# Zero stores inside the counting stage, and a carry that writes merged rows, in a graph network kernel

## The edit

The zero stores are issued by the sync queue within the block of the counting stage. The edge stage of the max layer runs a second, reversed scan over each group, so that every row, not only the last of a segment, holds the segment's maximum in its tile. The carry also loads the first row of each tile, shifts its scanned rows by one tile (the column before), merges the two, and stores the merged row for each tile behind the edges in `part`. A node whose segment crosses tiles has an index there, so `node_results` gathers one row for a node; it loads all its indices once.

```diff
-def zero_heads(pr, zeros, buffers):
-...
-            act.wait_ge(made.sem, made.at(1))
-...
-                    act.dma_start(flat[j], zeros[:, 0:flat.shape[2]]).then_inc(done.sem, 16)
+def zero_buffers(zeros, buffers):
+    for buf in buffers:
+...
+            yield flat[j], zeros[:, 0:flat.shape[2]]
 def count_nodes(pr, C, zeros, buffers):
+            @block.sync
+            def _(sp):
+                sp.wait_ge(zeros_made.sem, 1)
+                n = 0
+                for rows, source in zero_buffers(zeros, buffers):
+                    sp.dma_start(rows, source).then_inc(zeros_written.sem, 16)
+                    n += 16
+                sp.wait_ge(zeros_written.sem, n)
             @block.vector
             def _(v):
                 v.memset(zero[:, :], 0.0).then_inc(zr.sem, 1)
+                v.memset(zeros[:, :], 0.0).then_inc(zeros_made.sem, 1)
...
 def mlp_edges(pr, C, table, heads, part, be2, We2):
-                    v.tensor_tensor_scan(top[:, :], slots["fk"][k][:, :, :].rearrange("p j e -> p (j e)"), msgT_ps[:, :],
+                    fk = slots["fk"][k]
+                    ch.link(v.tensor_tensor_scan(rise[:, :], fk[:, 0:HALF], msgT_ps[:, :], -BIG, ALU.add, ALU.max))
+                    v.tensor_tensor_scan(top[:, ::-1], fk[:, 1:HALF + 1][:, ::-1], rise[:, ::-1],
                                          -BIG, ALU.add, ALU.max).then_inc(c["peaked"].sem, 1)
...
 def carry(pr, C, kind, part, keep, H=0):
+                sp.dma_start(h_rows[:, :, :], view[:, :, 0, :]).then_inc(ld.sem, 16)
...
+                if kind == "sum":
+                    ch.link(v.tensor_tensor(h_rows[:, :, :], h_rows[:, :, :], back[:, :, :], ALU.add))
+                elif kind == "sum_max":
+                    ch.link(v.tensor_tensor(h_rows[:, :, 0:D], h_rows[:, :, 0:D], back[:, :, 0:D], ALU.add))
+                    ch.link(v.tensor_tensor(h_rows[:, :, D:W], h_rows[:, :, D:W], back[:, :, D:W], ALU.max))
+                else:
+                    own, old, both = h_rows[:, :, W:W + H], back[:, :, W + D:W + D + H], peak2[:, :, 2, :]
+                    ch.link(v.tensor_tensor(both, own, old, ALU.max))
+                    ch.link(v.tensor_tensor(peak2[:, :, 0, :], own, both, ALU.subtract))
+                    ch.link(v.tensor_tensor(peak2[:, :, 1, :], old, both, ALU.subtract))
+                    marks["exp2"] = ch.n
+                    v.wait_ge(ex.sem, ex.at(3))
+                    for q, rows in enumerate((h_rows, back)):
+...
+                    ch.link(v.tensor_tensor(h_rows[:, :, 0:W], h_rows[:, :, 0:W], back[:, :, 0:W], ALU.add))
...
-                act.dma_start(carry_dram.rearrange("(b r) w -> r b w", r=RB), back[:, :, :]).then_inc(st.sem, 16)
+                act.dma_start(part[NE:NE + ET, :].rearrange("(b r) w -> r b w", r=RB), h_rows[:, :, :]).then_inc(st.sem, 16)
...
 def node_results(pr, C, kind, part, ix, has, result, H=0, eps=0.0):
+                sp.dma_start(index_all[:, :], ix[1]).then_inc(ld.sem, 16)
...
-                        for q, (rows, src) in enumerate(((own[k], part), (old[k], carry_dram))):
-                            for t in range(NG):
-                                gp.indirect_dma_start(rows[:, t, :], None, src,
-...
+                        for t in range(NG):
+                            gp.indirect_dma_start(own[k][:, t, :], None, part,
+                                                  bass.IndirectOffsetOnAxis(ap=index[k][:, t:t + 1], axis=0)).then_inc(got[k].sem, 16)
...
+                def set_out(g, k):
+                    v.tensor_copy(index[k][:, :], index_all[:, bass.ds(NG * g, NG)]).then_inc(placed.sem, 1)
...
+                    if not soft:
+                        ch.link(v.tensor_tensor(result[:, tiles, :], o[:, :, :], over(has, W), ALU.mult))
+                    else:
+                        ch.link(v.tensor_scalar(scale[:, :, :], o[:, :, D:W], eps, None, ALU.add))
+                        ch.link(v.reciprocal(scale[:, :, :], scale[:, :, :]))
+                        ch.link(v.tensor_tensor(scale[:, :, :], scale[:, :, :], over(has, H), ALU.mult))
+...
+                        finish(i, k)
+                        set_out(2 * i + (k + 2), k)
```

More of the change, by code:

```diff
@@ L108, in _ @@
             gp.wait_ge(s.sem, 7)
-def zero_heads(pr, zeros, buffers):
[L114 to L122, removed]
-            act.wait_ge(made.sem, made.at(1))
[L124 to L131, removed]
-                    act.dma_start(flat[j], zeros[:, 0:flat.shape[2]]).then_inc(done.sem, 16)
[L133 to L142, removed]
+def zero_buffers(zeros, buffers):
+    for buf in buffers:
+        w = buf.shape[1]
+        q = -(-w * (NE // P) // zeros.shape[1])
+        while (NE // P) % q:
+            q += 1
+        flat = buf.rearrange("(q p r) w -> q p (r w)", p=P, q=q)
+        for j in range(q):
+            yield flat[j], zeros[:, 0:flat.shape[2]]
 def block_at(b):
@@ L249, in count_nodes @@
             "hist_zero", "hist_onehot", "hist_used", "hist_summed", "hist_copied", "hist_dve"))
+        zeros_made, zeros_written = pr.count("zeros_made"), pr.count("zeros_written")
         digits = ((C.lo_d, C.hi_d), (C.lo_s, C.hi_s))
         with nc.Block() as block:
+            @block.sync
[6 more added lines that the diff above has]
+                sp.wait_ge(zeros_written.sem, n)
             @block.vector
@@ L547, in node_bounds @@
         n = [pr.sb(f"nb_i{j}", [P, NT], I32, ctx) for j in range(4)]
-        out_i = [pr.sb(f"nb_out{j}", [P, NT], I32, ctx) for j in range(6)]
+        out_i = [pr.sb(f"nb_out{j}", [P, NT], I32, ctx) for j in range(4)]
         dv, st = pr.count("bounds_dve"), pr.count("bounds_stored")
@@ L568, in _ @@
                     ch.link(v.tensor_tensor(spans[:, :], spans[:, :], has[:, :], ALU.mult))
-                    ch.link(v.tensor_scalar(f[1][:, :], f[1][:, :], -1.0, 0.0, ALU.add, ALU.max))
-                    ch.link(v.tensor_copy(out_i[3 * j + 2][:, :], f[1][:, :]))
+                    ch.link(v.tensor_tensor(f[1][:, :], f[1][:, :], f[0][:, :], ALU.subtract))
+                    ch.link(v.tensor_scalar(f[1][:, :], f[1][:, :], float(NE), None, ALU.add))
+                    ch.link(v.tensor_tensor(f[1][:, :], f[1][:, :], spans[:, :], ALU.mult))
+                    ch.link(v.tensor_tensor(f[1][:, :], f[1][:, :], f[0][:, :], ALU.add))
+                    ch.link(v.tensor_copy(out_i[2 * j + 1][:, :], f[1][:, :]))
                     ch.link(v.tensor_scalar(f[3][:, :], has[:, :], -float(NE), float(NE), ALU.mult, ALU.add))
                     ch.link(v.tensor_tensor(f[3][:, :], f[3][:, :], start[:, :], ALU.add))
-                    ch.link(v.tensor_copy(out_i[3 * j][:, :], f[3][:, :]))
+                    ch.link(v.tensor_copy(out_i[2 * j][:, :], f[3][:, :]))
             @block.sync
             def _(sp):
-                sp.wait_ge(dv.sem, 32)
+                sp.wait_ge(dv.sem, 38)
                 for j, rows in enumerate((C.ix_dst, C.ix_src)):
-                    for q in range(3):
-                        sp.dma_start(rows[q], out_i[3 * j + q][:, :]).then_inc(st.sem, 16)
-                sp.wait_ge(st.sem, 96)
+                    for q in range(2):
+                        sp.dma_start(rows[q], out_i[2 * j + q][:, :]).then_inc(st.sem, 16)
+                sp.wait_ge(st.sem, 64)
 def tile_starts(pr, C, order):
@@ L1495, in fk_of @@
             return lambda g: view[bass.ds(g, 1), par, :, 0:P].to_broadcast([D, G // 2, P])
+        HALF = G // 2 * P
+        half = lambda a, q: a[q * D:(q + 1) * D, 0:HALF].rearrange("p (j e) -> p j e", e=P)
         loads = common_loads(C.src_col_i, C.dst_col) + [
             ("heads", [P, G, H2], F32, [(whole3, tile_rows(heads))]),
-            ("fk", [P, G // 2, P], F32, [(lambda a: a[0:D, :, :], fk_of(0)), (lambda a: a[D:P, :, :], fk_of(1))]),
+            ("fk", [P, HALF + 1], F32, [(lambda a: half(a, 0), fk_of(0)), (lambda a: half(a, 1), fk_of(1))]),
         ]
@@ L1537, in compare @@
                         .then_inc(c["same"].sem, 1)
+                for k in range(S):
+                    ins = v.memset(slots["fk"][k][:, HALF:HALF + 1], -BIG)
+                ins.then_inc(c["ends"].sem, 1)
+                v.wait_ge(c["ends"].sem, c["ends"].at(1))
                 v.wait_ge(c["edge_w"].sem, c["edge_w"].at(32))
@@ L1687, in gcn_edges, with carry @@
             c[n].passed(NGRP)
-def carry(pr, C, kind, part, carry_dram, keep, H=0):
+def carry(pr, C, kind, part, keep, H=0):
     nc = pr.nc
@@ L1698, in carry @@
         t_rows = pr.sb("c_rows", [RB, NB, W + H], F32, ctx)
+        h_rows = pr.sb("c_heads", [RB, NB, W + H], F32, ctx)
         wide = pr.sb("c_wide", [RB, NB, W], F32, ctx)
-        n = [pr.sb(f"c_buf{j}", [P, ET], F32, ctx) for j in range(6 if soft else 3)]
+        n = [pr.sb(f"c_buf{j}", [P, ET + 1], F32, ctx) for j in range(6 if soft else 3)]
         back = pr.sb("c_back", [RB, NB, 2 * W if soft else W], F32, ctx)
+        peak2 = pr.sb("c_peak2", [RB, NB, 3, max(H, 1)], F32, ctx)
```

(123 more changed lines are left out.)

86 lines of the change are left out of this document (25 added, 61 removed).

## The program it belongs to

```python
edge_index = jnp.stack([src, dst])
h = jnp.maximum(_layernorm(x), 0.0)
x = x + L0(h, edge_index)        # attention with 8 heads: segment softmax and sum over src
h = jnp.maximum(_layernorm(x), 0.0)
x = x + L1(h, src, dst)          # gated messages: segment_sum and segment_max over dst, then a node MLP
h = jnp.maximum(_layernorm(x), 0.0)
x = x + L2(h, edge_index, ea)    # two attention layers with edge features, softmax over dst
h = jnp.maximum(_layernorm(x), 0.0)
x = x + L3(h, edge_index)        # sum over dst, scaled by the degrees
```

## Baseline

| what | value |
|---|---|
| time, median of 3 runs | 15,398.93 us (15,397.17 to 15,412.63) |
| profiled execution, own time / span | 15,399.66 us / 15,397.6 us |
| busy: PE, DVE, ACT, POOL | 62%, 46%, 15%, 66% |
| counting products, 3136 of them (L286) | from 261.49 us, 567.32 us |
| DMA share, 44 to 258 us | 0.99, at 418 GB/s |
| DMA share, 258 to 830 us | 0.08, at 34 GB/s |
| first carry: load of last rows / store of carry rows | issued at 4646.64 / 4687.12 us |
| edge stage of the max layer, 5190 to 7380 us | 2190 us, DMA share 0.72, granted clock 0.80 |
| its scan (L1561), 196 of them | 1.220 us each (median) |

### Profiler output for the unedited kernel

The page is one execution under the profiler, slowest core; times in us unless marked ns, Lnnn a source line. Parts: engine busy times, 40 slices in busy tenths (PEclk is TensorE's granted clock), DMA queues, the critical chain, the costliest instruction groups (busy, mean ns, idle before and its releaser), DMA issues. The chain is left out here.

```text
span 15397.6 us, 219406 instructions
## 1 busy us (share of the span) xinstructions
PE 9598.3 (62%) x68328; PEld 8583.9 (56%) x68328; DVE 7052.0 (46%) x11156; ACT 2237.0 (15%) x4844; POOL 10146.3 (66%) x11165
## 2 busy tenths in 40 slices
PE   3937999965550666666167888835888871555551
PEld 2827888855550555665146777724777761445450
DVE  3735555547773355555224555532555553111111
ACT  0002222223330111111011111101111110000000
POOL 0047777766665677777517777766777764677776
PEclk9999999976665688888556777755777775555555
DMA  7012222235541677777215555523555551222221
GB/s 296 0 38 52 58 57 58 57 63 102 102 99 38 163 189 190 189 191 189 61 33 107 120 119 118 119 62 87 119 119 119 119 103 33 51 54 53 54 53 37
DMA packets 3584742, 1489.57 MB, mean 97 GB/s; under 512 B 2831101, under 2 KB 3429634, under 8 KB 3577878
## 3 DMA queue, kind: packets, MB, share of 16 engines
q1 hardware_dynamic: 3241538, 823.94, 24.8%
q0 software_dynamic: 325568, 548.54, 14.3%
q10 hardware_dynamic: 17556, 116.14, 1.8%
HBM read 914.41 MB, written 573.34 MB: 97 GB/s over the span
## 5 line engine op out<-in xcount | busy, mean ns | idle before, releaser
L928 POOL DMA_INDIRECT t_rows<-KV,t_index x3136 | 3008.5, 959 | 981.7 <-issue 908.5
L928 POOL DMA_INDIRECT m_rows<-T,m_index x1568 | 1695.5, 1081 | 492.4 <-issue 450.6
L359 POOL DMA_INDIRECT sorted_rows<-rank_row,rank_place x1568 | 1583.1, 1010 | 499.1 <-issue 477.2
L928 POOL DMA_INDIRECT g_rows<-HN,g_index x1568 | 1479.4, 943 | 631.0 <-issue 477.5
L750 POOL DMA_INDIRECT heads<-pj_res,pj_idx x490 | 484.3, 988 | 1514.9 <-issue 1069.2
L1671 PE MATMUL g_sum_ps<-g_rows,g_same 128*128 128x64 f32 x3136 | 719.3, 424 | 912.0 <-DMA g_rows<-HN,g_index 890.4
L1671 PEld LDWEIGHTS g_sum_ps<-g_rows,g_same 128*128 128x128 f32 x3136 | 683.6, 330 | 989.5 <-issue 989.5
L1654 DVE TENSOR_TENSOR g_same<-g_row_ps,g_seg 128x1024 f32<-128x1024 f32 x196 | 240.0, 1224 | 1721.4 <-PE g_row_ps L1664 1721.4
L1421 PE MATMUL t_head_ps<-t_heads,t_same 128*128 128x64 f32 x6272 | 1022.7, 331 | 0.0
L1445 PE MATMUL t_sum_ps<-t_vals,t_same 128*128 128x65 f32 x6272 | 1009.6, 328 | 2.6 <-DVE t_vals L1380 2.6
L1445 PEld LDWEIGHTS t_sum_ps<-t_vals,t_same 128*128 128x128 f32 x6272 | 975.8, 245 | 2.8 <-DVE t_vals L1380 2.8
(11 more groups left out here) (311 smaller groups left out, 22902.4 us busy)
## 6 DMA issues: line engine op xcount, KB each, us to landing
part<-t_out SPq DMA_DIRECT2D x392, 264.0 KB
heads<-zeros ACTq DMA_DIRECT2D x49, 2048.0 KB, 48.8
m_heads<-heads SPq DMA_DIRECT2D x196, 512.0 KB
part<-m_out SPq DMA_DIRECT2D x196, 512.0 KB
t_heads<-heads SPq DMA_DIRECT2D x392, 256.0 KB
part<-a_out SPq DMA_DIRECT2D x196, 320.0 KB, 2.8
a_rows<-sorted_rows SPq DMA_DIRECT2D x196, 292.0 KB, 3.8
rank_heads<-heads SPq DMA_DIRECT2D x196, 288.0 KB
```

Of the source, the lines that this page charges most:

```text
L359: gp.indirect_dma_start(C.sorted_rows, bass.IndirectOffsetOnAxis(ap=place[k][:, t:t + 1], axis=0), row[k][:, t, :], None).then_inc(scatter ...
L928: gp.indirect_dma_start(self.rows[k][:, t, :], None, self.table, bass.IndirectOffsetOnAxis(ap=self.slot[index][k][:, t:t + 1], axis=0))\
```

## A guess before measuring

A different thing bounds each of three places: waiting on zero-store issue, GpSimd's gather issue in node results, and added carry and scan work. 15,399 - 211 - 612 - 12 + 27 + 10 = about 14,600 us, range 14,550 to 14,700.

## Measured

The kernel now needs 5.0% less time.

The changed kernel takes 14,632.3 us (median of 4 runs, 14,621.7 to 14,635.6), the kernel before 15,402.7 us beside it: a ratio of 0.9498, with a 95% interval of 0.9482 to 0.9514, or 770 us less. The profiled execution took 14,635.56 us, its span is 14,633.7 us. The table gives the two spans stage by stage, each from the start of the work named in it, by the traces.

A forecast was written before the change was run, and what follows sets the result against it.

The forecast's parts named there:

- The issue of the zero stores is pure waiting: Before the count: the activation queue issues zero stores while no compute engine works; moving them under the count saves 211 us.
- Each call of the node results is bound by the issue of gathers: Node results, five calls: GpSimd's gather issue sets the time; removing 490 carry gathers at 1.249 us saves 612 us.
- the new wait for a buffer: Node results: landing 2.5 us plus two to four short vector operations fits in 8.7 us of the other buffer's gathers.
- The merge in the carry costs 27 us: Carry, five calls: head-row loads and merges, one to eight vector operations and an Exp, add some 27 us, all on the path.
- shorter last groups: Node results: shorter last groups save some 12 us over the five calls.
- The second scan of the max layer is hidden: Max layer: 239 us if exposed, but VectorE idles 659 us at its first operation of a group; charged 10 us.
- The sort and the other stages stay as they were: Sort and remaining stages: the forecast sum holds no term for them.
- the strongest case against: Gathers left bound by memory latency (+612 us), second scan exposed (+239 us): 15,451 us; chance of slower 0.02.

## Review

### Why the prediction was right, and where it was 32 us off

The forecast was 14,600 us, the measured time 14,632 us, within the range of 14,550 to 14,700 us. The main cause of the gain is the removal of 490 indirect gathers from the node results: each cost 1.25 us of GpSimd's time on the path, and with as many put back (into a tile that nothing reads) the changed kernel took 613 us more, 15,246 us. The second cause is the wait for the zero stores' issue ahead of the count: with that part of the change alone the kernel took 15,189 us in place of 15,399 us, 210 us less. By the traces the difference from the forecast is 18 us of the max layer's second scan, 12 us of the sort and 3 us of the five calls of carry and node results.

- *The issue of the zero stores is pure waiting (211 us), and the stores fit under the count.* Right. The count keeps its 567 us with the stores beside it.
- *Each call of the node results is bound by the issue of gathers (612 us), and the new wait for a buffer fits beside the other buffer's gathers.* Right: in the max layer's results the groups come 8.75 us apart, where they came 17.76 us apart.
- *The merge in the carry costs 27 us, and shorter last groups give 12 us back.* The first is right, the second is not, and that the sum comes out is luck. From the load of the last rows to the first gather the five calls take 30 us more. From the last gather to the next stage they take 4 us more, and not 12 us less: the last operation on the results ends at most 3.4 us behind the last gather, where it was up to 7.6 us, but in no call did the next stage begin sooner than 7.2 us behind that gather, and after the change 8.4 us behind it in four calls of five. The gathers themselves became 629 us shorter, 17 us more than the 612 us for 490 of them: the 490 that stay are shorter (476.3 us busy before, 467.7 us after), and so are the gaps between them. Together the calls lost 594 us, and the forecast was 612 + 12 - 27 = 597 us.
- *The second scan of the max layer is hidden, and costs 10 us.* This is the term that was mis-sized: it measured 28 us. VectorE's idle time did hide it, as forecast. The step that failed was to count only VectorE's chain. The stage is bound by GpSimd's gathers, and in this stage an operation on VectorE with both operands in SBUF holds a gather that begins in it: the gather ends only behind the operation, and takes up to 1.99 us in place of 0.95 us. With the second scan left out the stage took 2186.5 us; with both scans and the tile between them in PSUM it took 2189.5 us, and 2217.3 us with that tile in SBUF. The price is smaller than 196 scans of 1.22 us. Only 88 gathers began early enough in a scan to be held, while 106 began in its last 0.15 us and were not. And the holds by the scan add up to 60 us, but those by the other two operations with both operands in SBUF fell by 31 us, as the gathers start at other times against them.
- *The sort and the other stages stay as they were.* The sort was 12 us longer; a second execution of the kernel before differed from the first by 8 us there. The difference lies in scatters that are held in the same way (69 us of excess in the first execution, 77 us in the second, 81 us after the change). Why they fall otherwise is not explained.
- *In the strongest case against, the gathers that are left take twice their time and the scan is exposed, 15,451 us.* That sum adds 239 us for an exposed scan to a forecast that already holds 10 us for it, so it should be 15,441 us. Nothing rests on it, and the gathers that are left did not become longer: their median stayed at 0.944 us.

The Trainium skill bears on the scan. Its page "SBUF — State Buffer", section "Who interferes with whom", states that a VectorE instruction with two SBUF inputs contends with a GpSimd instruction that reads SBUF, and that one with at most one SBUF input does not, outside the 2-port performance modes. The traces agree: all 434 gathers over 1.0 us of the max layer after the change began in operations with two SBUF inputs, and moving one input to PSUM took the scan's share away. The same section tells of a probe in which `tensor_tensor` did not stall DMA; here `tensor_tensor` did hold indirect gathers (179 times, 86 us in sum), and the measurement decides.

### What to carry to other kernels

In a stage that GpSimd's gathers bound, look not only at how long VectorE's operations are, but where their operands lie: idle time on VectorE doesn't make an operation free if it holds the engine that sets the pace, and one operand in PSUM can make it free. The sign stood in the profile of the kernel before: its median gather in this stage took 946 ns, its longest 1987 ns. An operation taken away behind the last gather gains nothing where the next stage waits for something else. A chain of gathers of equal length is priced by its count: the price of one from the trace, times the number, gave 612 us, and putting 490 gathers back cost 613 us. And a long stretch of issue by a queue ahead of a block barrier is a wait like any other: issued inside a block that computes for longer than the stores need, it cost nothing here (567 us of products over 211 us of stores).

### What the runs showed of the hardware

A held gather ends at a fixed time behind the operation that held it: 0.82 us (0.80 to 0.84) after the end of the scaled maximum or of the message product, in 728 cases of the kernels before and after, and 0.75 us (0.74 to 0.78) after the end of the second scan.

Two operands in SBUF are not the only thing that holds one. In the projections of the kernel after, 12 of the 16 scatters that began in a copy of 128x448 fp32 elements, which reads one operand, took over 1.0 us (up to 1.20 us), and each ended 0.85 to 0.86 us after the end of the copy.

The counting stage took the same time at both levels of TensorE's granted clock. These are its stretches in the kernel before and in the kernel after (columns: stretch, length, busy us of PE, PEld, DVE, ACT, POOL, granted clock, DMA share, GB/s):

```profile
261.00:829.00 568.00, 567.49 (x3138) 456.95 (x3138) 438.46 (x781) 0.00 (x0) 0.00 (x0) 1.00 0.08 32
```

```profile
50.00:618.00 568.00, 567.79 (x3138) 455.56 (x3138) 438.52 (x781) 0.00 (x0) 0.00 (x0) 0.50 0.45 191
```

The level of 1.00 (2.4 GHz) in the first and 0.50 (1.2 GHz) in the second is not the work of the change: a second execution of the kernel before had 0.50 there as well and took as long, and one with the stores alone moved had 1.00. In the first stretch of 568 us the DMA share was 0.08, in the second, with the stores in it, 0.45, and the products did not become slower.
